# Embedding rows gathered by 16 and 32 examples from one joined table, and x, its layouts and x_bd kept as rings of quarters

### Which function is being tuned?

```python
e = jnp.stack([tbl_0[ids[:, 0]], tbl_1[ids[:, 1]], ..., tbl_38[ids[:, 38]]], axis=1)      # (1024, 39, 16)

def _cin_layer(X0, Xi, W, b):
    H = W.shape[0]                                    # 128
    F0_, Fi = (X0.shape[1], Xi.shape[1])              # 39 and 39 or 128
    Wr = W.reshape(H, F0_, Fi)
    return jnp.einsum('hjk,bjd,bkd->bhd', Wr, X0, Xi) + b[None, :, None]

Xi, res = X0, []
for W, b in [(W0, b0), (W1, b1), (W2, b2)]:
    Xi = _cin_layer(X0, Xi, W, b)
    res.append(Xi.sum(axis=2))
z = jnp.concatenate(res, axis=1)                      # (1024, 384)
h = jnp.concatenate([z, dense_ctx], axis=1)
h = jnp.maximum(h @ W_top1 + b_top1, 0.0)             # 400 -> 512
h = jnp.maximum(h @ W_top2 + b_top2, 0.0)             # 512 -> 256
y = h @ W_top3                                        # 256 -> 1
```

### Which lines change?

The 39 tables are one tensor, and the row numbers are the ids plus each field's first row, added once by VectorE. One gather now takes 16 examples of 8 fields (four first units, 5 gathers each) or 32 examples of 4 fields (30 later units, 10 gathers each): 320 gathers in all, spread by `GATHERS` over the groups, 23 of them ahead. `emb` is a ring of four quarters. Each unit, those of the first tile too, is written to DRAM as 63 rows by three transfers and read back as 60 rows of `x_f`; the 18 layout copies of a quarter read `x_f` in SBUF. `x_bd` is made by quarters. At the start the layouts of quarter 0 are filled half by half, TensorE no longer turns the gathered rows, `w1` comes in four loads issued by ScalarE, and its low part is made in three batches. ScalarE issues the loads of `w2` and of the tower at group 3.

```diff
--- before.py
+++ after.py
...
 LAYOUTS = (NA + NB) * SPK
+RING = 4
+WRAPPED = 24
+TURNED_ROWS = F + WRAPPED
+TURNS = 3
+FIRST_UNITS = 4
+UPQ = 2
+
+
+class Unit(NamedTuple):
+
+
+    first: int
+    b0: int
+    nb: int
+    slot: int
+    col: int
+    offset: int
+
+    @property
+    def fields(self):
+        return P // self.nb
+
+    @property
+    def gathers(self):
+        return -(-F // self.fields)
+
+    @property
+    def row(self):
+        return self.nb * D
+
+
+def make_units():
+
+    units, first, b0, offset = [], 0, 0, 0
+    while b0 < B:
+        nb = QG * GB // (UPQ if len(units) < FIRST_UNITS else 1)
+        q = b0 // (QG * GB)
+        unit = Unit(first, b0, nb, q % RING, first % (-(-F * QG * GB // P)) * D, offset)
+        units.append(unit)
+        first, b0, offset = first + unit.gathers, b0 + nb, offset + TURNED_ROWS * unit.row
+    return units, first, offset
+
...
@@ -66,17 +112,17 @@
 ZLEAD = 4
 
 L0_PLACES = [(0, 4), (0, 5), (0, 6), (0, 8), (0, 9), (1, 0), (1, 1)]
-X_BD_PLACES = [11, 6]
-X_F_LOADS = [(0, F), (F, 16), (F + 16, WRAP - F - 16)]
-XF = 16 * len(X_F_LOADS)
-
-AHEAD = 18
+FILLS = NA + NB
+PRODUCTS_FIRST = {2: 5, 4: 7, 6: 9, 7: 11}
+PRODUCTS_LATER = {1: 4, 3: 6, 5: 8, 6: 10}
+X_BD_PLACES = [13, 1, 6, 9]
+
+W1_LOADS = 4
 W1_PIECES = 20
-WARM, WARM_STEP = 7, 4
-NOW_FIRST = [2, 3, 2, 3, 3, 2, 3, 3, 0, 0, 0, 0, 0, 0, 0, 0]
-NEXT_FIRST = [0, 0, 0, 0, 0, 0, 0, 0, 0, 3, 3, 3, 3, 3, 3, 4]
-NOW = [3, 2, 3, 3, 3, 3, 0, 0, 0, 0, 0, 0, 0, 0, 0, 0]
-NEXT = [0, 0, 0, 0, 0, 0, 0, 3, 2, 3, 2, 3, 2, 3, 2, 2]
+W1_EARLY, W1_MIDDLE = 5, 10
+WARM_FROM, WARM_TO, WARM_STEP = 3, 15, 4
+AHEAD = 23
+GATHERS = [4, 3] + [3, 2] * (TILES * GPT // 2 - 1)
 
...
+
+def turns_done(q):
+
+    return 16 * TURNS * (UPQ * (q + 1) if q < 2 else FIRST_UNITS + q - 1)
+
+
 def dve_steps(n):
 
...
@@ -155,7 +211,7 @@
         w0_two = scaled[0:KR, :, :].rearrange("p s n -> p (s n)")[:, 0:2 * KT * H].rearrange(
             "p (a k h) -> p a k h", a=2, k=KT)
         spread = scaled[0:WRAP, :, :].rearrange("f s n -> f (s n)")[
-            :, 2 * KT * H:2 * KT * H + (NA + NB) * KR].rearrange("f (n r) -> f n r", n=NA + NB)
+            :, 2 * KT * H:2 * KT * H + FILLS * KR].rearrange("f (n r) -> f n r", n=FILLS)
         parts = sb("parts", [P, PARTS, H])
         x2 = sb("x2", [P, 2, H])
         x_diag = sb("x_diag", [P, 2, QG, GB, FJ])
...
@@ -243,9 +297,39 @@
 
         block = ctx.enter_context(nc.Block())
 
+        def turned_at(u, row, dims):
+
+            return bass.AP(turned.tensor, UNITS[u].offset + row * UNITS[u].row, dims)
+
+        def write_turned(eng, u, which):
+
+            unit = UNITS[u]
+            last = unit.gathers - 1
+            row, g0, n, parts_ = [(0, 0, last, P), (last * unit.fields, last, 1, (F - last * unit.fields) * unit.nb),
+                                  (F, 0, WRAPPED // unit.fields, P)][which]
+            frm = emb[0:parts_, unit.slot, unit.col + g0 * D:unit.col + (g0 + n) * D].rearrange("p (g d) -> p g d", d=D)
+            eng.dma_start(turned_at(u, row, [[D, parts_], [P * D, n], [1, D]]), frm).then_inc(s_turned, 16)
+
+        def read_x_f(eng, u, n, written):
+
+            unit = UNITS[u]
+            b = unit.b0 % P
+            eng.dma_start(x_f[0:n, b:b + unit.nb, :].rearrange("f b d -> f (b d)"),
+                          turned_at(u, 0, [[unit.row, n], [1, unit.row]])).then_inc(written, 16)
+
+        def read_lays(eng, u, written):
+
+            unit = UNITS[u]
+            c, q = unit.b0 % (QG * GB) * D, unit.b0 // (QG * GB)
+            for n, rotations in enumerate(ROTATIONS):
+                for k, r in enumerate(rotations):
+                    at = unit.b0 % P
+                    eng.dma_start(x_lay[k * F:(k + 1) * F, q % 2, n, c:c + unit.row],
+                                  x_f[r:r + F, at:at + unit.nb, :].rearrange("f b d -> f (b d)")).then_inc(written, 16)
+
         def first_copy(copy, m, written):
 
-            pair, half = m % ((NA + NB) // 2), m // ((NA + NB) // 2)
+            pair, half = m % (FILLS // 2), m // (FILLS // 2)
...
@@ -263,66 +347,58 @@
 
         @block.sync
         def _(sp):
-            def load_ids(t):
-                sp.dma_start(ids_tile[:, :], ids[t * P:(t + 1) * P, :]).then_inc(s_ids, 16)
-
-            sp.dma_start(ids_first[:, :], ids[0:P, :]).then_inc(s_ids_first, 16)
+            sp.dma_start(ids_sb[:, :], ids).then_inc(s_ids, 16)
+            sp.dma_start(bases_sb[:, :], bases).then_inc(s_ids, 16)
             sp.dma_start(ident[:, :], identity).then_inc(s_const, 16)
+            sp.dma_start(w0_two[:, 0], w0a).then_inc(s_w0, 16)
+            sp.dma_start(w0_two[:, 1], w0b).then_inc(s_w0, 16)
+            sp.dma_start(spread, spreads).then_inc(s_const, 16)
             sp.dma_start(mask[:, :], row_mask).then_inc(s_const, 16)
             sp.dma_start(b0_sb[:, :], b0).then_inc(s_const, 16)
             sp.dma_start(b2_sb[:, :], b2).then_inc(s_const, 16)
             sp.dma_start(parts[:, B1, :], bass.AP(b1.tensor, 0, [[0, P], [1, H]])).then_inc(s_const, 16)
-            sp.dma_start(spread, spreads).then_inc(s_const, 16)
-            sp.dma_start(w0_two[:, 0], w0a).then_inc(s_w0, 16)
-            sp.dma_start(w0_two[:, 1], w0b).then_inc(s_w0, 16)
-            sp.dma_start(w1_raw, w1_t).then_inc(s_w1, 16)
-            sp.dma_start(w2[:, :, :], w2_t).then_inc(s_w2, 16)
-            sp.dma_start(wt1_z[:, :, :], wt1[0:3 * H, :].rearrange("(l p) n -> p l n", p=P)).then_inc(s_top, 16)
-            sp.dma_start(wt2_sb[:, :, :], wt2.rearrange("(l p) n -> p l n", p=P)).then_inc(s_top, 16)
-            sp.dma_start(wt3_sb[:, :], wt3).then_inc(s_top, 16)
-            sp.dma_start(bt1_sb[:, :], bt1).then_inc(s_top, 16)
-            sp.dma_start(bt2_sb[:, :], bt2).then_inc(s_top, 16)
-            load_ids(1)
-            sp.wait_ge(s_pad, 2)
-            sp.dma_start(wt1_dense[0:NDENSE, :], wt1[3 * H:3 * H + NDENSE, :]).then_inc(s_top, 16)
+
+            def fetch_first(unit):
+
+                sp.wait_ge(s_gather_first[unit], 16 * UNITS[unit].gathers)
+                for which in range(1 if unit == 0 else TURNS):
+                    write_turned(sp, unit, which)
+                sp.wait_ge(s_turned, 16 * TURNS * (unit + 1))
+                read_x_f(sp, unit, WRAP, s_xf_first[unit])
+                if unit >= UPQ:
...
+
+            def fetch(t, q):
+
+                n = QUARTERS * t + q
+                u = n + FIRST_UNITS - 2
+                sp.wait_ge(s_gather[n % RING], 16 * GQ * ((n - n % RING) // RING + (n % RING > 1)))
+                for which in range(TURNS):
+                    write_turned(sp, u, which)
+                sp.wait_ge(s_turned, turns_done(n))
+                wait(sp, s_xf, t, 16 * QUARTERS, 16 * (q - 2))
+                wait(sp, s_xt, t, QUARTERS, q + 1 - QUARTERS)
+                wait(sp, s_lay[q % 2], t, 16 * LAYOUTS * QUARTERS // 2, 16 * LAYOUTS * (q // 2 - QUARTERS // 2))
+                read_x_f(sp, u, WRAP, s_xf)
 
             def lay_out(t, q):
 
 
+                fetch(t, q)
                 wait(sp, s_z, t, GPT, QG * (q - 1))
-                if q == 0:
-
-                    wait(sp, s_xf, t, XF, XF)
-                cols = x_f[:, :, :].rearrange("f b d -> f (b d)")[:, q * QC:(q + 1) * QC]
-                for n, rotations in enumerate(ROTATIONS):
-                    for k, r in enumerate(rotations):
-                        sp.dma_start(x_lay[k * F:(k + 1) * F, q % 2, n, :], cols[r:r + F, :]).then_inc(s_lay[q % 2], 16)
+                wait(sp, s_xf, t, 16 * QUARTERS, 16 * (q - 1))
+                read_lays(sp, QUARTERS * t + q + FIRST_UNITS - 2, s_lay[q % 2])
 
             def load_diagonal(t, q):
 
-                wait(sp, s_xbd, t, 2, q // 2 + 1)
+                wait(sp, s_xbd, t, QUARTERS, q + 1)
...
                                  x_bd[rows, QG * q:QG * (q + 1), :]).then_inc(s_diag[q % 2], 16)
 
-            def turn(t):
-
-
-                wait(sp, s_gather, t, 16 * F, 0)
...
@@ -336,24 +412,19 @@
                 lay_out(t, 2)
                 load_diagonal(t, 1)
                 lay_out(t, 3)
-                if not first and not last:
-                    turn(t + 1)
                 if not first:
                     store(t - 1)
                 load_dense(t)
                 load_diagonal(t, 2)
-                if first:
-                    turn(t + 1)
                 if not last:
-                    x_f_layout(t + 1)
                     lay_out(t + 1, 0)
                 load_diagonal(t, 3)
                 if not last:
                     lay_out(t + 1, 1)
                     load_diagonal(t + 1, 0)
 
-            sp.wait_ge(s_xf, XF)
-            lay_out(0, 1)
+            for unit in range(FIRST_UNITS):
+                fetch_first(unit)
             sp.wait_ge(s_diag0, 2)
             load_diagonal(0, 0)
...
@@ -363,17 +434,16 @@
 
         @block.gpsimd
         def _(pool):
-            def gather(to, indices, fields, gathered, issued=None):
```

(318 more changed lines are left out.)

47 lines of the change are left out of this document (18 added, 29 removed).

### What does the profiler show before the change?

One profiled execution on the slowest core, in us unless ns is written; L12 is line 12 of the kernel. 1 busy time (PEld: TensorE's weight loads), 2 busy tenths in 40 slices (PEclk: granted clock), 3 DMA queues, 4 the chain that ended last, 5 costly groups with the idle time before them and its releaser, 6 DMA issues.

```text
span 1358.9 us, 22647 instructions
## 1 busy us (share of the span) xinstructions
PE 1295.6 (95%) x6256; PEld 1072.1 (79%) x6256; DVE 1106.2 (81%) x2849; ACT 856.9 (63%) x2855; POOL 1063.7 (78%) x850
## 2 busy tenths in 40 slices
PE   0699999999999999999999999999999999999998
PEld 0577877888888788888888888887888888888887
DVE  2269999689986999779996899968997799968984
ACT  1156766466765777567775677657675667756773
POOL 7779899679986799778996789867997789845662
PEclk9889999999999999999999999999999999999999
DMA  6121231022111221113210221112211132101000
GB/s 231 33 68 49 37 82 47 17 45 64 48 48 45 32 58 41 42 45 64 56 44 18 47 65 48 48 44 33 55 41 46 46 63 56 42 16 39 6 1 1
DMA packets 100327, 64.90 MB, mean 48 GB/s; under 512 B 70821, under 2 KB 77069, under 8 KB 99525
## 3 DMA queue, kind: packets, MB, share of 16 engines
q1 hardware_dynamic: 89513, 60.70, 16.8%
q0 software_dynamic: 10688, 2.76, 2.7%
HBM read 14.02 MB, written 2.24 MB: 12 GB/s over the span
## 4 chain that ended last, share of the span: by engine, by line
PE 81%; POOL 9%; DVE 5%; issue 4%; ACT 1%; DMA 0%; POOLq 0%; DVEq 0%; ACTq 0%
PE y_act L753 27%; PE y_dve L753 26%; PE cin L744 13%; PE misc L787 5%; POOL parts L381 5%; PE g_ps L777 4%; DVE parts L631 4%; POOL emb_first L368 3%; POOL emb L368 2%; PE misc L798 1%; PE misc L808 1%; PE misc L723 1%; PE misc L800 0%; PE y_dve L732 0%; DVE z L593 0%
## 5 line engine op out<-in xcount | busy, mean ns | idle before, releaser
L445 ACT ACTIVATE scaled<-y_act,x_bd 128x128 f32<-128x128 f32 x2560 | 725.7, 374 | 407.3 <-PE y_act L753 392.5
L631 DVE SCALAR_TENSOR_TENSOR parts<-y_dve,x_bd,parts 128x128 f32<-128x128 f32 x2432 | 665.7, 339 | 175.2 <-PE y_dve L753 155.2
L381 POOL TENSOR_TENSOR parts<-parts,scaled 128x512 f32<-128x512 f32 x384 | 576.5, 1501 | 113.5 <-ACT scaled L445 93.0
L368 POOL DMA_INDIRECT emb<-in_tbl,ids_tile x295 | 284.2, 963 | 51.7 <-POOL parts L381 25.2
L753 PE MATMUL y_act<-w_hi,x_hi 128*128 128x512 f32 x640 | 320.7, 501 | 1.8 <-DVE x_lo L614 1.2
L753 PE MATMUL y_dve<-w_hi,x_hi 128*128 128x512 f32 (+1 forms) x640 | 287.7, 450 | 9.4 <-DVE parts L631 8.6
L744 PE MATMUL cin<-z,w 117*128 117x256 f32 (+1 forms) x896 | 268.3, 382 | 0.0
L753 PE MATMUL y_act<-w_hi,x_lo 128*128 128x512 f32 x640 | 251.9, 394 | 0.0
L753 PE MATMUL y_act<-w_lo,x_hi 128*128 128x512 f32 x640 | 250.5, 391 | 0.0
L753 PE MATMUL y_dve<-w_hi,x_lo 128*128 128x512 f32 (+1 forms) x640 | 244.4, 382 | 0.0
L753 PE MATMUL y_dve<-w_lo,x_hi 128*128 128x512 f32 (+1 forms) x640 | 243.7, 381 | 0.0
(11 more groups left out here) (90 smaller groups left out, 650.5 us busy)
## 6 DMA issues: line engine op xcount, KB each, us to landing
x_lay<-x_f SPq DMA_DIRECT2D x558, 78.0 KB
emb<-in_tbl,ids_tile POOLq DMA_INDIRECT x295
x_diag<-x_bd SPq DMA_DIRECT2D x256, 9.8 KB
g_sb<-in_w_t SPq DMA_DIRECT2D x1, 2496.0 KB, 13.1
w<-in_w_t SPq DMA_DIRECT2D x1, 2496.0 KB, 19.3
turned<-emb SPq DMA_DIRECT2D x7, 312.0 KB, 5.2
x_f<-turned SPq DMA_DIRECT2D x7, 312.0 KB
x_f<-turned SPq DMA_DIRECT2D x7, 128.0 KB
```

Of the source, the lines that this page charges most:

```text
L368: nc.gpsimd.indirect_dma_start(out=to[:, f * D:(f + 1) * D], out_offset=None, in_=tables[f], in_offset=bass.IndirectOffsetOnAxis(ap=indice ...
L381: nc.gpsimd.tensor_tensor(out_, a, b, ALU.add).then_inc(s_pool, 1)
L445: ins = nc.scalar.activation(to[:, k * H:(k + 1) * H], y_act[(AC * i + m) % ACT_BANKS][:, k * H:(k + 1) * H], ACT.Copy, scale=x_bd[:, i, j ...
L631: nc.vector.scalar_tensor_tensor(out=acc, in0=bank[:, k * H:(k + 1) * H], scalar=x_bd[:, i, j:j + 1], in1=acc, op0=ALU.mult, op1=ALU.add). ...
```

### How fast was the old version?

| | before |
|---|---|
| time, median of 3 runs | 1361.07 us (1360.95 to 1361.44) |
| the profiled execution: its time, its span | 1360.69 us, 1358.9 us |
| TensorE busy in the span | 1295.6 us (95%) |
| VectorE, ScalarE, GpSimd busy | 1106.2, 856.9, 1063.7 us |
| first matmul of layer 1 begins at | 77.08 us |
| chain that ended last | PE 81%, GpSimd 9%, VectorE 5%, issue 4% |

### Faster or slower?

New time over old: 1.0506, so slower.

The changed kernel takes 1430.16 us (median of 4 runs, 1427.17 to 1432.15) against 1361.01 us for the kernel before: 1.0506 times as long, 95% interval 1.0487 to 1.0525. I had forecast 1334 us and a gain. The profiled execution has a span of 1427.9 us.

A forecast was written before the change was run, and what follows sets the result against it. The prediction took the kernel, once it runs, to be bound by TensorE (busy 159.51 of 160 us). Its sum was 1361 - 34 (earlier start) + 7 (given back) = 1334 us, range 1324 to 1345 us.

The forecast's parts named there:

- early start: Start of the kernel: layer 1 begins near 43 us in place of 77.08 us, 34 us less.
- 7 us given back in the first tile: First tile: late loads issued by ScalarE about 6 us, w1 split, later products and x_bd quarters perhaps 1 us.
- The step that failed: Seven later tiles: same cost to within 2 us, with layer 1 and layer 0 products there neither removed nor added.
- two capacities: Later tiles: TensorE busy 159.51 of 160 us; 320 gathers for 312 still fit beside GpSimd's adds.
- The other side: All 32 quarters: smaller transfers and rings late, TensorE waits about 1.3 us each, 42 us, 1369 us; any slower time 0.04.
- The parts: Start: ids in at about 4 us, 5 gathers issued by about 11, fills at about 23, then 20 us to layer 1.
- The issue of seven loads by ScalarE: Group 3, first tile: late loads issued by ScalarE may stop TensorE for about 6 us.
- The other term: The split of w1, the later products and the quarters of x_bd add perhaps 1 us.

### Why was the prediction wrong?

I forecast 1334 us: 34 us from an early start, 7 us given back in the first tile, and nothing in the others. Measured were 1430.16 us, 5.06% slower than before.

**The main cause: each quarter's gathers end too late for the chain that hangs on them.** In the changed kernel 24.1 us pass in series from a quarter's tenth gather (636.37 us) to the first product of its layouts (660.44 us): the gather lands, the rows are written to DRAM and read back, SyncE issues 18 layout copies (13.6 us to the start of the last), and the last lands. With 23 gathers ahead of the first group the lead was some 3 us shorter than that here, so VectorE waited 79.8 us for layouts in 21 places and TensorE waited for VectorE. With 25 ahead, and nothing else changed, the kernel took 1353.12 us, 0.9952 of the kernel before; with 29 ahead 1354.56 us, 0.9965; with 21 ahead 1635.27 us, 1.2033. From 1.0506 to 0.9965 it is 0.0541 of 1361, so 74 us: that is the size of the main cause, out of the 96 us between forecast and measurement. The dose tells the mechanism: with 21 ahead the quarter's last gather comes some 7.5 us later and each quarter costs 6.9 us more, since nothing was in reserve; with 25 it comes a group, some 10 us, earlier and the waits are gone, and more lead than that brought nothing more.

The step that failed was that the seven later tiles would cost the same to within 2 us; from the first to the last of them the tower's activations were 1020.5 us apart and not 954.3, 66 us more. It rested on two capacities, that TensorE is busy 159.51 of 160 us and that as many gathers fit beside GpSimd's adds. Both are true. With 29 ahead TensorE is busy 160.00 of 160 us and GpSimd carries all its gathers. Capacity says nothing of order. In the kernel before, a whole tile was gathered and turned before its first layout, and the layouts were sent as soon as their buffer was free. In the changed one the last gather of a quarter, the write to DRAM and the read back, and its layouts follow on each other inside three groups. I counted this chain in no sum, though its parts stood in the profile before: the write of a tile to DRAM landing in 5.2 us, small loads in about 2 us, and 14.31 us of issue for the 18 layouts of a quarter (SyncE, 632.57 us).

**The other side was named, and priced too low.** I gave smaller transfers and rings that arrive late in each quarter as the strongest way to a slower time, at 1.3 us a quarter and 1369 us, with a chance of 0.04 for any slower time. It was this way, with the gathers as what came late. From the kernel with 29 ahead to the changed one the loss is 74 us over some 30 quarters, 2.5 us each. Part of it is the clock: after 4.57 us without a matmul the trace shows 0.50 for the next 4 us, with 11 matmuls where 4 us at 1.00 behind another wait hold 20. The Trainium skill (page "TensorE: Matmul & The Clock Gate", the section on the HAM clock gate) has the clock at full or at half and nothing between; the stretches of 0.50 and 1.00 agree.

**The early start was right in mechanism, and in size by two errors that cancel.** Layer 1 began at 43.11 us in place of 77.08, as forecast (near 43). The parts were less well hit: the first gather started at 8.14 us and not at 4, since the row numbers wait for the bases (landed at 7.37 us), and the fills began at 29.24 us and not at 23. From there to layer 1 it took 13.9 us and not 20, at a mean granted clock of 0.88, where the kernel before had 0.50 in much of this work. Two errors of 6 us took each other away, so that 34 us came out exactly is luck.

**The first tile gives back more than 7 us.** Even with the lead mended at 29 gathers, 1354.56 us is 27 us above the 1327 that the early start alone would leave (1361 less 34). The issue of seven loads by ScalarE had been forecast at 6 us. Spread over seven groups they cost 6.0 us less by the medians (1348.57 us, 0.9926), so this term was right: a small load behind the large ones holds the queue, for 6.59 us on SyncE before, for 4.37 us on ScalarE. The other term, the w1 split, later products and quarters of x_bd at 1 us, was the mis-sized one: with the loads spread the time is still 21 us above 1327. In the run with the loads spread TensorE stands idle for 5.18, 2.59 and 2.59 us before products of the first tile and for 3.13 us before x_diag, with the clock at 0.50 from 72 to 76 us. From 40 to 280 us its gaps over 0.3 us add up to 14.8 us; the kernel before has 6.2 us of them between the start of layer 1 and 280 us. Making three of the products earlier brought only about 3.5 us more (1345.19 us, ratio 0.99): gaps of 2.6 us remained, and what changed is the clock, 1.00 in place of 0.98 from 80 to 240 us. Before, this work lay in the start, where TensorE waited for gathers anyway; now it lies in the first groups, where TensorE is what sets the time; this is read from the two programs, no run moved the work back. How the 18 us that are left by the medians (1345.19 less 1327) divide between these waits, the clock and x_diag stays open.

**Each wait on the new chain is short; their number and the issue of the layouts make it long.** The trace has 2.28 us for the gather, 2.01 us for the write to DRAM and 2.26 us for the read of 120 KB. The Trainium skill ("DMA: Bandwidth & Descriptors", section "Anatomy of one DMA — SWDGE (gpsimd) path") puts about 2 us of fixed cost on each transfer sent by GpSimd, most of it the confirmation that the write has landed. The gather agrees with it; the two others are sent by SyncE, and their rows show the same size. Cutting the unit to a quarter did not cut the chain to a quarter: the write took 2.01 us where that of a whole tile took 5.2, and the 18 layouts of a quarter take 14.3 us to issue as before. And the chain is passed once a quarter, where before the gathers and the way through DRAM were passed once a tile.

### What carries over to other kernels?

When buffers become rings of smaller pieces, count for each piece the chain from the last input's issue to its first use, and set beside it how far ahead in the producer's program that input stands; that the engines have room for the work does not answer it. Where an input is issued between the steps of a slower stream, a few more issued ahead are the cheapest experiment: here two gathers, a group of some 10 us of lead, were worth 5.5% of the time. Moving transfers from an idle start into the steady part is paid by the engine that issues them; here seven loads in a row cost 6 us, and one to a group nearly nothing.

### What did the runs show of the hardware?

- Seven transfers in a row on ScalarE's queue: the first four took 0.36 to 0.80 us to issue, the fifth, of 2 KB, 4.37 us, with 3.7 MB sent ahead of it. On SyncE a load of 1 KB behind large ones had taken 6.59 us before. While the queue issues them the engine stands: ScalarE did nothing for 8.53 us. One by one, a group apart, each issue took 0.33 to 0.39 us, and TensorE's waits for ScalarE's scaled chunks fell from 6.6 to 0.7 us.
- An idle stretch of TensorE can cost twice, by itself and by the clock behind it: 4.57 us without a matmul was followed by 4 us at a granted clock of 0.50, 2.16 us without one by no fall. The length does not decide it alone: of two gaps of 2.6 us at the same place of two nearly equal kernels one was followed by 0.57 over 4 us, the other by 1.00. With layouts late in each quarter (21 gathers ahead) the granted clock of the middle stretch was 0.91.
